# One core: eight PSUM banks as one pool, gate logits as extra columns, short VectorE chains in single steps

### What does this kernel compute?

```python
def _L0_attn_ref(x, w_q, w_k, w_v, w_o):
    q, k = rope(rms_norm(x @ w_q)), rope(rms_norm(x @ w_k)); v = x @ w_v
    scores = jnp.tanh(q @ k.T / np.sqrt(8) / 50.0) * 50.0      # causal
    return (softmax(scores) @ v) @ w_o

def _L0_ffn_ref(x, ...):
    hn = _layernorm(x, ln1_g, ln1_b)
    q, k, v = hn @ wq + bq, hn @ wk + bk, hn @ wv + bv
    x = x + (softmax(q @ k.T / sqrt(8)) @ v @ wo + bo)
    hn2 = _layernorm(x, ln2_g, ln2_b)
    idx = jnp.argmax(hn2 @ gate_w + gate_b, axis=-1)
    mid = relu(einsum('th,ehf->etf', hn2, w1) + b1)
    y = einsum('etf,efh->eth', mid, w2) + b2
    return x + y[idx, jnp.arange(tokens)]

x = _layernorm(x + _L0_attn_ref(x, ...))
x = _layernorm(x + _L0_ffn_ref(x, ...))
```

### Which lines change?

The rings and the two single banks become eight banks. While the kernel is built, a loop goes through the order and gives each user of PSUM the bank (or aligned pair of banks) whose last reader stands earliest in the order. The gate's weights, multiplied through the output weights, become eight more columns of the second projections and of the second output product, so that the logits stand beside the second residual; its transpose, that transpose's copy and the gate product go. VectorE gets a copy of eight columns per half batch instead. Steps of several dependent VectorE instructions (normalising, moments, choice of expert) become one step each, so that other steps can stand between them. The first loads are split over two queues, with a semaphore of its own for the identity and one for the rope tables; rows of early tiles' numbers are loaded four at a time; the square root of two early batches takes eight instructions instead of ten. All ranks in ORDER are new; it has 183 ranks of fill steps instead of 191.

```diff
-RINGS = {'s': 2, 'p': 2}
-RING_OF = dict(a="p", b="s", d_mx="s", d="p", e="s", p="p", g="p")
+BANKS = 8
+TWO_BANKS = ("b_sc", "d_mx", "e_sc")
...
-LATE = dict(g_up="s")
...
 ORDER = {
...
-    "f_gate": (443, 552, 696, 828, 959, 1088, 1203, 1361, 1501, 1685, 1848, 1939, 2056, 2161, 2276, 2363),
...
+    "f_top": (434, 580, 723, 870, 1005, 1126, 1274, 1398, 1561, 1748, 1932, 2033, 2185, 2289, 2426, 2510),
...
-        ring = {k: [psum(f"ring_{k}{j}", [P, 1024 if k == "s" else 512]) for j in range(count)]
-                for k, count in RINGS.items()}
-        out1 = psum("out1", [P, 512])
-        out2 = psum("out2", [P, 512])
+        banks = psum("banks", [P, BANKS, 512])
...
+        place_of = {step: j for j, step in enumerate(order)}
+        homes, users, fillers, shape = {}, {}, {}, "full"
+        read_at, user_of = [-1] * BANKS, [None] * BANKS
         for j, (name, n) in enumerate(order):
+            if name[:4] in TWO_BANKS:
+                b = min(range(0, BANKS, 2), key=lambda b: max(read_at[b:b + 2]))
+                chosen = [b, b + 1]
+            else:
+                chosen = [min(range(BANKS), key=lambda b: read_at[b])]
             if name == "w_fill":
-                user = next((step for step in order[j:] if step[0] in READER and ring_of(*step) == "p"), None)
-                fillers[n] = (shape, *user)
+                assert read_at[chosen[0]] < j
+                fillers[n] = (shape, chosen[0], user_of[chosen[0]])
             elif name[:4] in TILE_SHAPE:
                 shape = TILE_SHAPE[name[:4]]
-            elif name in ON_TENSOR or name[:4] in ("b_sc", "d_mx", "e_sc"):
+            elif name in ON_TENSOR or name[:4] in TWO_BANKS:
                 shape = "full"
+            if name in READER:
+                homes[name, n] = chosen[0]
+                users[name, n] = sorted({user_of[b] for b in chosen if user_of[b]})
+                for b in chosen:
+                    assert read_at[b] < j
+                    read_at[b], user_of[b] = place_of[READER[name][2], n], (name, n)
 
...
-            return ring[k][turn[name, n] % RINGS[k]]
+            return banks[:, homes[name, n], :]
+
+        def unit(name, n):
+            return banks[:, homes[name, n]:homes[name, n] + 2, :]
...
-            for j, (dst, src) in enumerate(QKV1):
+            sp.dma_start(*EYE).then_inc(eye_in, 16)
+            load_x(0)
+            for dst, src in QKV1[0:2]:
                 sp.dma_start(dst, src).then_inc(qkv1_in, 16)
-                if j == 0:
-                    load_x(0)
-            for dst, src in BIASES:
+            load_x(1)
+            load_x(2)
+            sp.dma_start(*CONSTS[0]).then_inc(consts_in, 16)
+            for dst, src in WEIGHTS + BIASES:
                 sp.dma_start(dst, src).then_inc(weights_in, 16)
+            sp.dma_start(*CONSTS[1]).then_inc(consts_in, 16)
+            load_x(3)
 
             def g_row(s):
...
             def claim(name, n):
-                k = ring_of(name, n)
-                before = turn[name, n] - RINGS[k]
-                if before >= 0:
-                    user, at = turns[k][before]
+                for user, at in users[name, n]:
                     wait(pe, READER[user][0], at, READER[user][1])
...
             def a_xT(n):
+                if n == 0:
+                    pe.wait_ge(eye_in, 16)
                 wait_turn(pe, x_in[n % 4], n, 4, 16)
...
             def a_qkv(n):
+                if n == 0:
+                    pe.wait_ge(qkv1_in, 16 * len(QKV1))
...
-                nc.tensor.matmul(bank(f"d_qkv{t}", n)[:, 0:3 * D], hnT[:, t * P:(t + 1) * P], w_qkv2[:],
+                nc.tensor.matmul(bank(f"d_qkv{t}", n)[:, 0:3 * D + E], hnT[:, t * P:(t + 1) * P], w_qkv2[:],
                                  start=True, stop=True).then_inc(d_t.sem, 1)
...
             def f_y(n):
                 pe.wait_ge(f_s.sem, f_s.upto(n, "oT"))
                 if n == 0:
                     pe.wait_ge(fold_v.sem, fold_v.upto(0, "bo"))
                     pe.wait_ge(s_p.sem, s_p.upto(0, "onesb"))
-                nc.tensor.matmul(out2[:, 0:T * D].rearrange("p (t d) -> p t d", t=T), ones_bf[:],
-                                 out_parts[:].rearrange("p (a d) -> p a d", a=1).broadcast_to([P, T, D]), start=True, stop=False)
+                claim("f_y", n)
+                nc.tensor.matmul(bank("f_y", n)[:, 0:T * DE].rearrange("p (t d) -> p t d", t=T), ones_bf[:],
+                                 out_parts[:].rearrange("p (a d) -> p a d", a=1).broadcast_to([P, T, DE]), start=True, stop=False)
                 for t in range(T):
-                    mm = nc.tensor.matmul(out2[:, t * D:(t + 1) * D], oT2[:, t * P:(t + 1) * P], w_out2[:],
+                    mm = nc.tensor.matmul(bank("f_y", n)[:, t * DE:(t + 1) * DE], oT2[:, t * P:(t + 1) * P], w_out2[:],
                                           start=False, stop=(t == T - 1))
-                mm.then_inc(f_t.sem, 1)
-
-            def f_hT(n):
-                pe.wait_ge(f_v.sem, f_v.upto(n, "x2"))
-                for t in range(T):
-                    mm = nc.tensor.transpose(out2[:, t * P:(t + 1) * P], r2[:, n % 2, t, :], eye)
-                mm.then_inc(f_t.sem, 1)
-
-            def f_gate(n):
-                pe.wait_ge(f_s.sem, f_s.upto(n, "hT"))
-                if n == 0:
-                    pe.wait_ge(fold_v.sem, fold_v.upto(0, "w2"))
-                for t in range(T):
-                    mm = nc.tensor.matmul(out2[:, t * E:(t + 1) * E], h2T[:, t * P:(t + 1) * P], w_gate[:],
-                                          start=True, stop=True)
                 mm.then_inc(f_t.sem, 1)
...
+            def p_fold4(n):
+                pe.wait_ge(fold_v.sem, fold_v.upto(0, "sum"))
+                claim("p_fold4", n)
+                nc.tensor.transpose(bank("p_fold4", n)[:, 0:D], w_out2[:, 0:D], eye)
+                nc.tensor.transpose(bank("p_fold4", n)[:, D:2 * D], b_out2[:, 0:D], eye).then_inc(fold_t.sem, 1)
+
+            def p_fold5(n):
+                pe.wait_ge(gain_s.sem, gain_s.upto(0, "turned"))
+                claim("p_fold5", n)
+                nc.tensor.matmul(bank("p_fold5", n)[:, 0:E], t_y[:, 0, :], w_gate, start=True, stop=True)
+                nc.tensor.matmul(bank("p_fold5", n)[:, E:2 * E], t_y[:, 1, :], w_gate, start=True, stop=True
                                  ).then_inc(fold_t.sem, 1)
...
@@ -1075,10 +1110,9 @@
         @block.scalar
         def _(act):
             expert_of = {}
-            for dst, src in CONSTS:
-                act.dma_start(dst, src).then_inc(consts_in, 16)
-            for dst, src in WEIGHTS:
-                act.dma_start(dst, src).then_inc(weights_in, 16)
+            for dst, src in QKV1[4:] + QKV1[2:4]:
+                act.dma_start(dst, src).then_inc(qkv1_in, 16)
+            act.dma_start(*ROPE).then_inc(rope_in, 16)
...
+            def c_rec(n):
+                dve.wait_ge(c_t.sem, c_t.upto(n, "ob"))
+                inverses(bank("c_ob", n), rec1, c_v)
+
             def c_o(n):
-                dve.wait_ge(c_t.sem, c_t.upto(n, "ob"))
-                normalise(out1, rec1, o1, n, c_v)
-
-            def moments(r, st_, mv, n, steps_):
+                normalise(bank("c_ob", n), rec1, o1, n, c_v)
+
+            def sums_of(r, st_, steps_):
                 for t in range(T):
-                    last = nc.vector.bn_stats(st_[:, t, :], r[:, t, :])
...
+                nc.vector.tensor_scalar(x1[:, n % 4, t, D:], bank(f"d_qkv{t}", n)[:, 3 * D:3 * D + E], rl1[:, n % 2, 0, t:t + 1],
+                                        None, ALU.mult)
...
+            def f_lg(n):
                 dve.wait_ge(f_v.sem, f_v.upto(n, "x2"))
-                wait(dve, row_p, n - 1, "row")
-                moments(r2[:, n % 2], st3, mv3, n, f_v)
-
-            def f_pick(n):
-
-                def spread(a):
-                    return a[:].rearrange("p (t a) -> p t a", a=1).broadcast_to([P, T, E])
-                dve.wait_ge(f_t.sem, f_t.upto(n, "gate"))
...
                     dve.wait_ge(fold_v.sem, fold_v.upto(0, "b2"))
                 for t in range(T):
-                    last = nc.vector.scalar_tensor_tensor(lg[:, t, :], out2[:, t * E:(t + 1) * E], rl3[:, t:t + 1],
+                    last = nc.vector.scalar_tensor_tensor(lg[:, t, :], r2[:, n % 2, t, D:], rl3[:, t:t + 1],
                                                           b_gate[:, t, :], ALU.mult, ALU.add)
                 last.then_inc(f_v.sem, 1)
+
+            def f_top(n):
                 dve.wait_ge(f_v.sem, f_v.upto(n, "lg"))
                 nc.vector.tensor_reduce(top[:], lg[:], X, ALU.max).then_inc(f_v.sem, 1)
+
+            def f_rev(n):
                 dve.wait_ge(f_v.sem, f_v.upto(n, "top"))
                 for t in range(T):
                     last = nc.vector.scalar_tensor_tensor(rev[:, t, :], lg[:, t, :], top[:, t:t + 1],
                                                           const["revexp"][:, t * E:(t + 1) * E], ALU.is_ge, ALU.mult)
```

(210 more changed lines are left out.)

400 lines of the change are left out of this document (171 added, 229 removed), and 140 rows, old and new, of the table ORDER.

### Where does the old version spend its time?

The page is one execution under the profiler, slowest core; times in us unless marked ns, Lnnn a source line. Parts: engine busy times, 40 slices in busy tenths (PEclk is TensorE's granted clock), DMA queues, the critical chain, the costliest instruction groups (busy, mean ns, idle before and its releaser), DMA issues. The chain is left out here.

```text
span 548.3 us, 15131 instructions
## 1 busy us (share of the span) xinstructions
PE 488.7 (89%) x5301; PEld 302.8 (55%) x5301; DVE 433.9 (79%) x1153; ACT 404.6 (74%) x566; POOL 346.7 (63%) x665
## 2 busy tenths in 40 slices
PE   3589899999999999999999999999999989979981
PEld 2345454545555554554546556575555747669871
DVE  1638889889999899898989889999998968573542
ACT  1299769899999997888897989886877536425650
POOL 4257744568668757657747686686667264584664
PEclk9789899999999999999999999999999989998996
DMA  5802000000000000100022140001062094556530
GB/s 135 251 13 81 11 2 1 13 7 19 20 12 24 22 13 22 32 11 21 32 67 62 43 133 12 7 27 47 31 166 62 11 318 154 140 170 191 171 93 13
DMA packets 32915, 36.44 MB, mean 66 GB/s; under 512 B 8338, under 2 KB 24888, under 8 KB 32712
## 3 DMA queue, kind: packets, MB, share of 16 engines
q1 hardware_dynamic: 28796, 27.71, 17.7%
q0 software_dynamic: 2784, 6.43, 3.4%
q10 hardware_dynamic: 1260, 1.32, 0.8%
HBM read 22.51 MB, written 13.23 MB: 65 GB/s over the span
## 5 line engine op out<-in xcount | busy, mean ns | idle before, releaser
L1394 DVE TENSOR_REDUCE mx<-ring_s 128x4 f32<-128x1024 f32 x128 | 153.0, 1218 | 14.0 <-PE ring_s L922 12.5
L1150 ACT ACTIVATE p<-ring_s 128x1024 f32<-128x1024 f32 x128 | 126.3, 1029 | 20.7 <-PE ring_s L940 20.2
L1096 ACT ACTIVATE p<-ring_s 128x1024 f32<-128x1024 f32 x96 | 97.4, 1029 | 13.5 <-PE ring_s L826 12.7
L1629 POOL TENSOR_SCALAR_AFFINE_SELECT p<-p 128x512 f32<-128x512 f32 (+1 forms) x96 | 74.6, 793 | 48.4 <-ACT p L1102 48.1
L1102 ACT ACTIVATE p<-p 128x2048 f32<-128x2048 f32 x64 | 94.6, 1491 | 1.7 <-issue 1.2
L954 PE MATMUL out<-p,v 128*32 128x256 f32 x1024 | 67.2, 388 | 0.2 <-DVE rb L1450 0.2
L1710 POOL DMA_INDIRECT out<-t_y,t_row x39 | 40.1, 1028 | 19.6 <-DVE t_y L1554 12.5
L922 PE MATMUL ring_s<-kc,qs 32*128 32x256 f16 x512 | 48.5, 277 | 3.8 <-DVE mx L1394 1.0
L1633 POOL TENSOR_SCALAR stack<-stack 128x256 f16<-128x256 f16 (+2 forms) x80 | 29.3, 386 | 33.3 <-DVE stack L1277 18.7
L778 PE MATMUL ring_p<-blank 128*128 128x256 f16 x184 | 40.5, 303 | 10.0 <-DMA w_qkv<-in_L_attn_w_v 9.2
L940 PE MATMUL ring_s<-qs,kc 32*128 32x256 f16 x512 | 45.2, 273 | 2.6 <-DMA qs<-mT 1.2
(11 more groups left out here) (211 smaller groups left out, 1047.5 us busy)
## 6 DMA issues: line engine op xcount, KB each, us to landing
w_up<-in_L_ffn_w SPq DMA_DIRECT2D x39, 256.0 KB, 3.0
routed_rows<-padrow SPq DMA_DIRECT2D x8, 660.0 KB, 5.4
t_row<-routed_rows SPq DMA_DIRECT2D x39, 132.0 KB, 2.4
xs<-in_L_attn_x SPq DMA_DIRECT2D x16, 128.0 KB, 2.2
pick_bits<-in_c_pick SPq DMA_DIRECT2D x1, 1024.0 KB, 5.4
routed_rows<-padrow SPq DMA_DIRECT2D x7, 132.0 KB, 2.1
out<-t_y,t_row POOLq DMA_INDIRECT x39
routed_rows<-row,pos POOLq DMA_INDIRECT x32, 2.6
```

The costliest lines, as they stand in the source:

```text
L1096: nc.scalar.activation(p1[:, u], bank(f"b_sc{u}", n)[:], ACT.Tanh, scale=float(ISQ / CAP)).then_inc(b_s.sem, 1)
L1150: nc.scalar.activation(p2[:, u], bank(f"e_sc{u}", n)[:], ACT.Exp, scale=float(ISQ)).then_inc(e_s.sem, 1)
L1394: nc.vector.tensor_reduce(mx2[:, t, 2 * pair:2 * pair + 2, 2 * k:2 * k + 2], bank(f"d_mx{j}", n)[:].rearrange("p (z g s) -> p z g s", z=2, ...
L1629: nc.gpsimd.affine_select(out=w, in_=w, compare_op=ALU.is_ge, fill=0.0, base=0, pattern=[[0, w.shape[1]], [1, P]], channel_multiplier=-1). ...
```

### How long did it take before?

| | before |
|---|---|
| median of 3 runs | 551.81 us (548.27 to 552.53) |
| the profiled execution's own time | 550.07 us |
| its span, first to last instruction | 548.3 us |
| mean granted TensorE clock | 0.973 of full speed |
| TensorE busy | 488.7 us, 89% of the span |
| VectorE busy | 433.9 us, 79% |
| ScalarE busy | 404.6 us, 74% |
| GpSimd busy | 346.7 us, 63% |

### Did it help?

Run time went down by 5.6%.

The changed kernel takes 517.16 us (median of 4 runs, 515.19 to 521.15) against 550.08 us in the same session: a ratio of 0.9437 on record, with a 95% interval of 0.9394 to 0.948 (the two medians alone give 0.940). The sum forecast 537 us, and its range began at 526 us; the gain is 33 us where 15 were forecast.

A forecast was written before the change was run, and what follows sets the result against it. The prediction took TensorE to set the pace nearly everywhere, with VectorE following. It summed 551.8 - 14 (gate work) + 3 (copies) - 2 (chains and pool) - 2 (start) to about 537 us, between 526 and 549.

The forecast's parts named there:

- TensorE sets the pace, and what leaves its list leaves the span.: Sixteen batches: TensorE, busy 94 to 96 of 100 us, sets the pace; work removed shortens the span if VectorE can follow.
- The sum's largest term: Second residual's and gate product's transposes on TensorE: 16.0 us removed, some 2 us added by eight columns, net about 14 us gained.
- The split chains and the bank pool are worth 2 us, as TensorE waits little behind the single banks.: Split chains and pool of eight banks: shorter waits behind the two single banks, counted as 2 us gained.
- VectorE gets 7 us of copies, of which 3 are felt.: VectorE: 32 copies of eight columns out of PSUM, 221 ns each, about 7 us, eating 3 us of the gain.
- The road to a slower kernel that the forecast named: VectorE packed so tightly that row maxima come late for score products: 557 us; chance of slower 0.08.
- The start gives 2 us.: Start: first product waits only for identity and first rows, not 9.2 us for projection weights; 2 us gained.
- Nothing at the end.: Last tiles: they stay a chain of TensorE and GpSimd, so nothing was counted there.

### Why the prediction had the direction and less than half of the size

**The main cause.** In the new order VectorE's time sets most of a batch's length, and the change lets VectorE run other steps between the links of its short chains. With the waits put back behind 13 small steps per batch, and every rank left alone, the kernel took 535.4 us against 517.2: 18.3 of the 33 us gained. With the chains put back as blocks it took 547.0 us, and nearly all of the gain was gone. The traces of the kernel before and the changed one agree: 592 and 793 of VectorE's instructions start ahead of the end of the one in front, and its overlaps and gaps under 0.1 us give back 21.7 us. That VectorE's time counts was shown by independent copies: some 14 us more of it, by estimate, made the kernel 11.6 us longer, of which up to 4 us may go with a lower granted clock of TensorE in those runs.

**"TensorE sets the pace, and what leaves its list leaves the span."** This step failed. The forecast took it from a TensorE that is busy for 94 to 96 of 100 us, and put VectorE, at 90, second. But a matmul's span is counted while it passes through, and at the same 95% the changed kernel got 1179 products through where there had been 1127. Also, the busy time holds fill products that nobody reads; in the kernel before they were

```profile
L778 PE MATMUL ring_p<-blank 128*128 128x256 f16 x184 | 40.5, 303 | 10.0 <-DMA w_qkv<-in_L_attn_w_v 9.2
```

or 40.5 of TensorE's 488.7 busy us. With two transposes and two gate products per batch put back, 15.5 us busy, the kernel took 522.9 us, 5.8 us more, not the 14 that were forecast for this term. The sum's largest term was more than twice too large.

**"The split chains and the bank pool are worth 2 us, as TensorE waits little behind the single banks."** This is the term that was far too small. It looked for the gain in TensorE's waits, and a link costs VectorE's time. A dependent step started 34 ns after the end of the one before, an independent one 83 ns before it, and such gaps are too short for the table of waits. A dozen of them per batch over sixteen batches do add up: the 13 waits put back cost 18.3 us. The page "VectorE: DVE Perf Modes" of the Trainium skill (The DRAIN you can't avoid) says of eight copies that a semaphore behind each costs nothing more than one behind the last, and its Rules for kernel authors would have one save operations, not semaphores. Here a wait cost about 117 ns where another instruction stood ready, and the 13 per batch 18.3 us in all; the measurement decides. The first of the two sections adds that an instruction which is not held starts earlier, and there the trace agrees (83 ns before the end of the one in front).

**"VectorE gets 7 us of copies, of which 3 are felt."** The price of one was right (217 ns against 221). As a copy overlaps its neighbour by some 80 ns, the 32 copies are worth some 4 us at most by estimate; they were not tried alone. The logits' addition, 221 ns before and 371 now, took 4.8 us more beside them, which the sum didn't have. The road to a slower kernel that the forecast named, VectorE packed too tightly, was the right engine: it is busy for 95 of 100 us now, but the links freed more of it than the copies and the additions took.

**"The start gives 2 us."** It gave 5.0: the first score product starts at 21.1 us instead of 26.1. **"Nothing at the end."** From the last scatter's start to the end it went from 61.9 to 59.0 us. (In the kernel before that scatter starts at 486.4 us; near 467 us stands the one of the batch before the last.)

**What the parts come to.** 5.0 for the start, 18.3 for the links, 5.8 for the gate work and 2.9 at the end are 32 of the 33 us. That they come so near is in part luck: the changed kernel was timed in another session than the two experiments behind the middle terms, in which the kernel before took 2.7 and 3.5 us less, and the interval of the gate term is some 5 us to either side. Each of the middle two was measured by putting it back into the changed kernel, so they need not add up like this from the other side. They don't: all of the new code with the old ranks took 565.3 us, 3% more than the kernel before. The gain needs the new order, and that order needs the pool of banks: under the old split 163 uses would wait for a reader that stands later in the order. With the old ranks the pool was worth up to 7.4 us (565.3 against 572.7; the intervals overlap a little, and the granted clock was lower too).

**What stays open.** The held waits account for about 11 us by the links counted in the trace, and 18.3 were measured. Blocks cost another 11.6 us: in their trace VectorE loses 13.7 us at links against the changed kernel, and stands idle for 14.5 us more. In that kernel the granted clock between 200 and 300 us was 0.97 where the changed one had 1.00, and TensorE was busy for 87.8 us instead of 95.2. How much of the rest is the lower of the two clock levels, and how much the place of the steps, was not separated. Nor was it found out in full why the old ranks with the new code are slower than the kernel before: in their trace, 15.8 us longer, VectorE's instructions add up to 11.9 us more and its idle stretches to 9.5 us more, while the links give back 5.7; why it waits longer is not shown.

### What carries over to other kernels?

Before the work that leaves an engine is taken off the time, ask whether that engine was full: compare instructions done per stretch, not the busy share, and test it by adding unread work to each candidate. On an engine that is near its limit, look at the start of each instruction against the end of the one before: chains of short dependent steps lose a little at every link, and other steps put between them win it back. If an order is fitted to the code, code and order must be judged together: the new code in the old order was 3% slower than the kernel before, and the new order with the chains in blocks gave nothing.

### What was not expected of the hardware?

An instruction of VectorE that depends on nothing recent starts about 80 ns ahead of the end of the one in front, whether that took 0.15 or 1.2 us (half of the 793 such starts lie 79 to 84 ns ahead); waiting for it moves the start to about 34 ns behind its end. The gap is short enough that no view of waits lists it, yet 13 such waits per batch made this kernel 3.5% slower (535.4 against 517.2 us).
